# An attention network's kernel: weight preparation moved into the attention blocks, and other places for the second layer's side work

## The chip, the cores and the metric

The kernel runs on one core of a Trainium2 chip. The metric is the time of one execution on the device, in microseconds (us).

## What is computed

Four sequences of 512 tokens with 256 features pass two layers. Each layer has an attention part and a feed forward part, and each part is `x = x + norm(part(norm(x)))`. All is float32; products are made from split operands (below).

```python
# layer 0, attention: 32 heads, 8 key heads of 64, 16 + 16 of each key's 64 features rotated
q = rope(x @ q_w.T);  k_rot = rope(x @ kr_w.T)
c = x @ down_w.T;     k_rest = c @ upk_w.T;   v = c @ upv_w.T
# layer 0, feed forward: a shared one and the best 2 of 8 experts
# layer 1, attention: 16 heads, keys and values from 64 latent features
q = x @ Wq;  kv = x @ Wkv_a;  c = rmsnorm(kv[:64]) * w;  k_rot = rope(kv[64:])
k, v = split((c @ Wkv_b).reshape(..., 128 + 128))
out = softmax(mask(q @ k.T) * scale) @ v @ Wo
# layer 1, feed forward: silu(x @ gate) * (x @ up) @ down
```

## The kernel before

Tokens lie on the 128 partitions; x stays in SBUF for the whole program. To multiply with float32 precision in the fast format, every operand is split into a high part, which ScalarE rounds (`ACT.Copy`), and a low part, which VectorE subtracts; TensorE then makes three products.

The program is a row of blocks with a barrier between them: constants, `split_weights` (L124) for layer 0, attention 0, feed forward 0, `split_weights` for layer 1, attention 1, feed forward 1. Within a block each engine has its own queue in program order, and semaphores join them.

`split_weights` loads factors of weights, multiplies pairs of them on TensorE (the folds, L208), so that the attention needs no second product for each token, and splits the results: ScalarE at L182 and L185, VectorE at L192 and L197. In layer 0 there are 2 loaded pieces and 4 folds; x is loaded only when the factors have landed (L174). In layer 1 there are 4 pieces and 12 folds: 4 for the query weights, split in two, and 8 for the output weights, kept whole.

`attention` (L1109) runs one list of steps on all engines, from `attention_steps` (L921): a prologue for the first sequence's input (statistics of the norm at L98, "center"; its application at L118, "norm"; transposes "xT" at L1595; keys, queries and their rotation at L1621, L1471 and L1310; for layer 1 the norm of the latent features, "cnorm", L1493 to L1504), then an opening, a loop over the middle sequences and a final one. A sequence has 4 pairs (layer 0) or 2 pairs (layer 1) of head groups, and a pair has 20 units: a block of scores (L1694), exponentials on ScalarE (L1375, L1377), the low part on GpSimd (L1315), and, two units later, the product with the values (L1707).

Between the units stands the side work, at places that a table written out by hand gives, `SLOTS`: 9 means behind unit 9's scores, 9.5 behind the value product that follows them. "tops" are products for the rows' maxima (L1659), which VectorE reduces (L1522 in layer 1). "row" is the transpose of such maxima (L1670); VectorE copies them, and a DMA of SyncE (L1747) brings them into the operand that the next units of that row need. The pair's units 0 and 1 need row 0, 2 to 5 row 1, 6 to 11 row 2, 12 to 19 row 3. "sums" brings the inverse sums of the pair before from DRAM and scales its output; "oproj" projects it (L1718); "y_first" and "y_rest" normalize the sequence before and add it to x. "early" is the next sequence's input work.

In the feed forward (L356) a tile is 128 hidden units; feed forward 0 has 14 of them for each sequence, and SyncE's queue has only the loads of weights, all at the beginning.

## Time and profile before

| | |
|---|---|
| median of 3 runs | 2251.81 us (2245.93 to 2256.64) |
| the profiled execution | 2249.43 us, of which the span from first to last instruction 2247.6 |
| mean granted TensorE clock | 0.938 |
| busy: TensorE, weight loads | 1911.9 us (85%), 1374.9 us (61%) |
| busy: VectorE, ScalarE, GpSimd | 1309.6 us (58%), 1114.0 us (50%), 907.5 us (40%) |
| DMA | 67.52 MB, mean 30 GB/s |

Shares of busy time are means over stages with different limits, so the stages are read one by one. In the rows below a line of the timeline has the start, the length, the engine, the line of the code, the operation, what is written from what, and in brackets how long the engine was idle before it and on whom it waited. PE is TensorE, PEld its weight loads, DVE VectorE, ACT ScalarE, POOL GpSimd, SPq SyncE's issues of DMAs. The clock is the share of 2.4 GHz that was granted to TensorE; it has two levels, 1.0 and 0.5. L12 is line 12 of the kernel before.

### The profile page before, as it was taken

The numbers are of one execution on the slowest core, as the hardware profiler recorded it, in microseconds if no ns is written. First come the engines' busy times: TensorE is split into PE (matmuls) and PEld (weight loads), VectorE is DVE, ScalarE is ACT, GpSimd is POOL, SyncE is SP. The second block draws the span as 40 slices with busy tenths as digits, with TensorE's granted clock in tenths as the row PEclk, the third lists the DMA queues.
The fourth block names the chain that finished last, engine by engine and source line by source line (L and its number), as shares of the span: only waits on it lengthen the run. The fifth ranks groups of instructions, "written<-read, shape, count | busy, mean of one in ns | idle before, by whom it ended". The sixth has DMA issues, their size and how long they took to land. (4 is left out here: it accounts for less than half of the span.)

```text
span 2247.6 us, 28420 instructions
## 1 busy us (share of the span) xinstructions
PE 1911.9 (85%) x8231; PEld 1374.9 (61%) x8231; DVE 1309.6 (58%) x2927; ACT 1114.0 (50%) x2102; POOL 907.5 (40%) x756
## 2 busy tenths in 40 slices
PE   3799879898898889896899895689999898997897
PEld 2566556565565556564577674566676576665676
DVE  4566656666676656763765653455456456544665
ACT  2377656676576656675322221146455354465222
POOL 2376646566466646664000000234345245343000
PEclk7799999999999999998999997689999999998999
DMA  2001101110101101013200002000000000002100
GB/s 91 19 16 40 35 28 42 37 40 21 50 31 39 35 25 49 29 31 87 69 8 1 0 0 110 7 1 11 11 21 21 5 17 20 11 11 59 36 20 19
DMA packets 37535, 67.52 MB, mean 30 GB/s; under 512 B 13072, under 2 KB 16144, under 8 KB 37008
## 3 DMA queue, kind: packets, MB, share of 16 engines
q1 hardware_dynamic: 37392, 65.83, 9.3%
q8 instruction: 63, 1.03, 0.2%
q14 instruction: 80, 0.66, 0.1%
HBM read 62.53 MB, written 2.88 MB: 29 GB/s over the span
## 5 line engine op out<-in xcount | busy, mean ns | idle before, releaser
L1315 POOL TENSOR_TENSOR a_probs_l<-a_probs,a_probs_h 128x512 fp32r<-128x512 f32 x480 | 632.5, 1321 | 662.6 <-PE a_pv L1707 376.6
L1375 ACT ACTIVATE a_probs_h<-a_score 128x512 fp32r<-128x512 f32 x480 | 287.5, 599 | 387.3 <-PE a_score L1694 381.2
L1377 ACT ACTIVATE a_probs<-a_score 128x512 f32<-128x512 f32 x480 | 285.6, 595 | 21.3 <-POOL a_probs_l L1315 21.1
L1659 PE MATMUL a_top<-a_keyh,a_qa 128*128 128x128 f32 (+3 forms) x768 | 254.8, 407 | 45.3 <-DVE a_mcol L1517 34.5
L1522 DVE TENSOR_REDUCE a_mcol<-a_top 128x2 f32<-128x512 f32 (+3 forms) x272 | 171.1, 656 | 118.5 <-PE a_top L1663 74.4
L1707 PE MATMUL a_pv<-a_probs_h,a_Vh 128*128 128x512 f32 x480 | 227.6, 474 | 9.7 <-POOL a_probs_l L1315 9.7
L1694 PE MATMUL a_score<-a_qa,a_keyh 128*128 128x512 f32 x480 | 202.2, 421 | 11.3 <-DMA a_mrow<-a_mrow 6.9
L1659 PEld LDWEIGHTS a_top<-a_keyh,a_qa 128*128 128x128 f32 x768 | 153.5, 209 | 84.2 <-DVE a_mcol L1517 55.0
L516 ACT ACTIVATE f_sg<-f_gate 128x512 f32<-128x512 f32 x88 | 52.6, 598 | 295.8 <-PE f_gate L697 295.8
L1707 PE MATMUL a_pv<-a_probs_l,a_Vh 128*128 128x512 f32 x480 | 193.6, 403 | 0.0
L1707 PE MATMUL a_pv<-a_probs_h,a_Vl 128*128 128x512 f32 x480 | 193.4, 403 | 0.0
L1310 POOL TENSOR_TENSOR a_rot<-a_rot,a_crossed 128x512 f32<-128x512 f32 (+2 forms) x160 | 159.0, 1000 | 65.1 <-DVE a_crossed L1475 64.8
L1517 DVE CUSTOM_DVE_ANT_0 a_top<-a_top,layer_mask_row 128x384 f32<-128x384 f32 (+1 forms) x256 | 157.8, 640 | 46.5 <-PE a_top L1659 41.2
L1386 ACT ACTIVATE a_drow<-a_pv 1x512 f32<-1x512 f32 x192 | 113.2, 590 | 130.2 <-PE a_pv L1707 126.0
L111 POOL TENSOR_TENSOR f_out_rstd<-f_out_var,all_minus_half 128x4 f32<-128x4 f32 x10 | 13.0, 1305 | 375.9 <-DVE f_out_var L106 375.9
L1393 ACT ACTIVATE t_out<-a_pv 64x256 f32<-64x256 f32 x384 | 145.5, 379 | 6.9
L622 DVE TENSOR_TENSOR f_hf<-f_sg,f_up 128x512 f32<-128x512 f32 x88 | 60.4, 686 | 119.5 <-PE f_misc L771 79.7
L1694 PE MATMUL a_score<-a_mrow,a_keyl 65*128 65x512 f32 x320 | 129.8, 405 | 0.0
L1707 PEld LDWEIGHTS a_pv<-a_probs_h,a_Vh 128*128 128x128 f32 x480 | 94.3, 196 | 38.0 <-POOL a_probs_l L1315 19.2
L1694 PEld LDWEIGHTS a_score<-a_qa,a_keyh 128*128 128x128 f32 x480 | 93.7, 195 | 38.2 <-issue 17.3
L1471 DVE TENSOR_TENSOR a_rot<-a_misc,all_cos 128x512 f32<-128x512 f32 (+2 forms) x144 | 74.7, 519 | 68.7 <-PE a_misc L1621 59.5
L1548 DVE TENSOR_TENSOR t_out<-t_out,a_rtile 128x512 f32<-128x512 f32 x88 | 88.9, 1010 | 43.9 <-DMA a_rtile<-a_recips 43.1
(234 smaller groups left out, 4217.1 us busy)
## 6 DMA issues: line engine op xcount, KB each, us to landing
a_rtile<-a_recips SPq DMA_DIRECT2D x176, 128.0 KB, 2.9
f_stage<-in_f_weights SPq DMA_DIRECT2D x22, 384.0 KB, 3.3
a_wq_raw<-in_a_query SPq DMA_DIRECT2D x16, 512.0 KB, 3.5
t_wo<-in_a_out SPq DMA_DIRECT2D x16, 512.0 KB, 3.5
a_rowsums<-a_drow SPq DMA_DIRECT2D x192, 2.0 KB
t_out<-a_recips SPq DMA_DIRECT2D x4, 512.0 KB, 6.1
a_w_factor<-in_a_nope SPq DMA_DIRECT2D x1, 2048.0 KB, 8.0
a_w_factor<-in_a_wo SPq DMA_DIRECT2D x1, 2048.0 KB, 14.2
```

Source lines behind the costliest of these rows:

```text
L1310: nc.gpsimd.tensor_tensor(dst, dst, at(crossed, r % 2 * CW, (64, heads), (1, 64)), ALU.add).then_inc(rotated, 1)
L1315: nc.gpsimd.tensor_tensor(probs_l[:, i % 2, :], probs[:, i % WHOLE, :], probs_h[:, i % 3, :].bitcast(F32), ALU.subtract).then_inc(lows_rea ...
L1375: nc.scalar.activation(probs_h[:, i % 3, :], score[i % 2][:], ACT.Exp, scale=scale)
L1377: nc.scalar.activation(probs[:, i % WHOLE, :], score[i % 2][:], ACT.Exp, scale=scale).then_inc(probs_ready, 1)
L1386: nc.scalar.activation(drow[32 * slot:32 * slot + 1, :], bank[sums_at:sums_at + 1, :], ACT.Copy).then_inc(drow_done, 1)
L1393: ins = nc.scalar.activation(dst, v[:, odd::2, :], ACT.Copy)
L1517: nc.vector.tensor_tensor_reduce(bank, bank, w["mask_row"][:, 4 * P - n:4 * P], 1.0, MASKED, ALU.add, ALU.max, mcol[:, q, heads[0]:heads[0 ...
L1522: nc.vector.tensor_reduce(mcol[:, q, heads[0]:heads[-1] + 1], v, AX.X, ALU.max).then_inc(top_free, 1)
L1548: nc.vector.tensor_tensor(o, o, r, ALU.mult).then_inc(scaled, 1)
L1659: ins = nc.tensor.matmul(topb[i % 2][:, c * n:(c + 1) * n], qa[:, p % 2, h, q * P:(q + 1) * P], kh, start=not shared, stop=not latent and ...
L1694: ins = nc.tensor.matmul(bank[:], st, mv, start=(t == 0), stop=(t == len(terms) - 1))
L1707: ins = nc.tensor.matmul(pvb[group % 2][:], vals(V, h, k), e, start=(k == 0 and t == 0), stop=(k == q and t == 2))
```

## The change

- Layer 0: the blocks of constants and of `split_weights` are gone. x is the first DMA, then come the factors, the rope weights and the constants, all issued by attention 0's SyncE queue into memory that is still free. Splits ("wsplit") and folds ("fold") are steps of the prologue (`early_prepared`), and the constants are cast in two steps of VectorE.
- Layer 1: the factors are loaded by feed forward 0's SyncE queue during its last sequence, each when the tiles whose weights lie there have been used. The attention's tiles lie in the same memory (`lent_memory`). The folds and splits are again steps of the prologue. GpSimd's memsets in both prologues wait until the norm has been applied.
- Layer 1's `SLOTS` have other places for all side work.

The core of the diff:

```diff
+            if lent and out is None:
+                for t, dst, src in lent["loads"]:
+                    sp.wait_ge(dn_done, (NSEQ - 1) * NT + t + 3)
+                    sp.dma_start(dst, src).then_inc(lent["landed"], 16)
...
     (True, 0): {
-        "row0": [17],
-        "row1": [19],
+        "row0": [18.5],
+        "row1": [19.5],
         "row2": [4],
-        "row3": [9],
-        "sums": [0, 3, 3, 6, 6, 8, 8, 10, 10, 12],
-        "y_first": [15, 15, 15],
-        "oproj": [13, 14],
-        "query": [2, 3, 4, 5, 6, 7, 8, 9],
-        "queryT": [11, 11, 12, 12, 13, 13, 14, 14],
-        "tops0": [16, 16],
-        "tops1": [17, 17, 18, 18],
-        "tops2": [0, 1, 1, 2, 2, 3, 3, 3],
-        "tops3": [5, 5, 6, 6, 7, 7, 8, 8],
+        "row3": [10],
+        "sums": [1, 1, 1.5, 4, 4.5, 6.5, 8.5, 8.5, 8.5, 13],
+        "y_first": [17.5, 17.5, 17.5],
+        "oproj": [14.5, 14.5],
+        "query": [4.5, 5, 5, 7, 7, 7.5, 8, 9.5],
+        "queryT": [10, 10, 11, 11, 12.5, 13, 13.5, 14.5],
+        "tops0": [16, 17],
+        "tops1": [17.5, 18, 18.5, 18.5],
+        "tops2": [0, 0, 1, 1, 2, 3, 3, 3.5],
+        "tops3": [4, 4, 6, 6.5, 7, 7, 8, 9.5],
     },
     (True, 1): {
-        "row2": [4],
-        "row3": [9],
-        "sums": [3, 5, 6, 8, 8, 10, 10, 12, 12, 14],
-        "early": [0, 1, 2, 3, 4, 4, 5, 5, 7, 9, 10, 11, 11, 12, 12, 13, 14, 14, 16, 16, 17, 17, 18, 18, 19, 19],
-        "y_rest": [11, 14],
-        "oproj": [17, 18],
-        "tops2": [0, 1, 1, 2, 2, 3, 3, 3],
-        "tops3": [5, 5, 6, 6, 7, 7, 8, 8],
+        "row2": [4.5],
+        "row3": [11],
+        "sums": [2, 2, 5.5, 7.5, 8.5, 11.5, 13, 14.5, 16.5, 18.5],
+        "early": [0, 1, 2, 2.5, 4, 4, 4.5, 4.5, 6.5, 9, 10.5, 10.5, 10.5, 11.5, 11.5, 13, 13.5, 13.5, 15, 15.5, 16.5, 16.5, 17, 18.5, 18.5, 19],
+        "y_rest": [10, 13],
+        "oproj": [19, 19.5],
+        "tops2": [0.5, 0.5, 1, 1.5, 2, 3.5, 3.5, 4],
+        "tops3": [4.5, 4.5, 5.5, 5.5, 6, 8.5, 9, 10.5],
...
+    def early_prepared():
+
+        center, norm = [lambda: add("center")], [lambda: add("norm")]
+        xT = [lambda k=k: add("xT", k, ring="m") for k in range(KD)]
+        keys = [lambda j=j: rope("key", j) for j in range(TT)]
+        split = [lambda i=i: add("wsplit", i) for i in range(prep[0])]
+        fold = [lambda i=i: add("fold", i) for i in range(prep[1])]
+        if not latent:
+            return ([lambda: add("constants")] + center + split + fold[:2] + norm + fold[2:] + [lambda: add("tables")] +
+                    xT + query_weights(0) + keys + [lambda h=h: add("keyT", h, ring="m") for h in range(NKV0 // 2 - 1)] +
+                    [lambda: add("hold", NKV0 // 2 - 1, ring="m")] + query(0) + queryT(0))
+        queries = query(0)
+        return (center + split[:2] + fold[:2] + norm + xT + split[2:3] + fold[2:4] + keys + [lambda: add("cnorm")] +
+                fold[4:] + split[3:] + queries[1::2][:2] + [lambda: add("hold", 0, ring="m")] + queries[1::2][2:] + queries[0::2] + queryT(0))
...
+                            pool.wait_ge(const_made, 1)
                         norm.power(nc, pool, nx)
...
                     if kind == "norm" and steps is prologue:
+                        if prep:
+
+                            pool.wait_ge(xn_ready, 1)
...
+                    if kind == "wsplit":
+                        raw, hi, _ = pieces[args[0]]
+                        if args[0] == 0:
+                            act.wait_ge(*(prep["landed"] if latent else (pieces_in, 32)))
+                        nc.scalar.activation(hi, raw, ACT.Copy).then_inc(weight_high, 1)
...
+                    if kind == "constants":
+                        nc.vector.memset(const["minus_half"][:], -0.5).then_inc(const_made, 1)
+                        nc.vector.memset(w["mask_row"][:, 0:3 * P], 0.0)
+                        dve.wait_ge(x_first, 16)
...
+                    if kind == "tables":
+                        dve.wait_ge(const_in, 7 * 16)
+                        nc.vector.tensor_copy(w["identb"][:], ident[:])
+                        nc.vector.tensor_copy(w["mask_row"][:, 3 * P:4 * P], stores["mask_q"])
+                        nc.vector.tensor_copy(w["mask_k"][:], stores["mask_k"]).then_inc(const_made, 1)
+                    if kind == "wsplit":
+                        raw, hi, lo = pieces[args[0]]
+                        if lo is None:
+                            continue
+                        dve.wait_ge(weight_high, highs["wsplit", args[0]])
+                        nc.vector.tensor_tensor(lo, raw, hi.bitcast(F32), ALU.subtract).then_inc(weight_low, 1)
...
+                    if kind == "fold":
+                        t, = args
+                        if t == 0:
+                            pe.wait_ge(*(prep["landed"] if latent else (factors_in, 48)))
+                        if 2 <= t < NSPLIT + 2:
+                            pe.wait_ge(weight_low, lows["fold", t - 2])
+                        elif t >= NSPLIT + 2:
+                            pe.wait_ge(weight_high, highs["fold", t - 2])
+                        for part, col, n, stat, mov, start, stop in folds[t][0]:
+                            ins = nc.tensor.matmul(pvb[t % 2][part:part + stat.shape[1], col:col + n], stat, mov,
+                                                   start=start, stop=stop)
+                        ins.then_inc(fold_ready, 1)
+                    if prep and steps is prologue and not latent:
+                        if kind == "xT" and args[0] == 0:
+                            pe.wait_ge(const_in, 7 * 16)
+                        if kind == "top" and args[:2] == (0, 0) and args[2][0] == 0:
+                            pe.wait_ge(const_made, 2)
+                    if prep and steps is prologue and kind == "key" and args[0] == 0:
+                        pe.wait_ge(weight_low, lows["wsplit", 0] if latent else len(lows))
+                    if prep and steps is prologue and latent and kind == "query" and args[-1] == TT:
+                        pe.wait_ge(weight_low, len(lows))
+                    if prep and steps is prologue and latent and kind == "top" and args[:2] == (0, 0) and args[2][0] == 0:
+                        pe.wait_ge(weight_high, highs["wsplit", len(pieces) - 1])
...
+            if latent:
+                sp.wait_ge(lent["landed"], 16 * len(lent["loads"]))
+                sp.dma_start(w["norm_w"][:], a["norm_w"]).then_inc(lent["landed"], 16)
+            if not latent and prep:
+                sp.dma_start(*prep["x"]).then_inc(x_first, 16)
+                for dst, src in prep["factors"](spare):
+                    sp.dma_start(dst, src).then_inc(factors_in, 16)
+                for dst, src in prep["raw"](spare):
+                    sp.dma_start(dst, src).then_inc(pieces_in, 16)
+                for name in ("ident", "kcos", "ksin"):
+                    sp.dma_start(flat(w["tables"][name]), a[name]).then_inc(const_in, 16)
...
+        "loads": [(0, wo, a["a1_wo"]), (5, nope, a["a1_nope"]), (7, bk, a["a1_bk"]), (7, bv, a["a1_bv"]),
+                  (10, rope, a["a1_rope"]), (10, key, a["a1_key"]), (11, mask, a["mask_q"])],
```

`pe.wait_ge` and `act.wait_ge` on "landed" guard the first fold and the first split of layer 1. The 7 loads of `lent_memory` hold 2048 (wo), 2048 (nope), 512, 512 (bk, bv), 1024, 128 (rope, key) and 64 KB (mask). The norm's own scale is loaded by attention 1's SyncE.

## Rows read from the trace of the kernel before

**Rows 1.** By stretch: length, busy PE, PEld, DVE, ACT, POOL (count), clock, DMA share, GB/s.

```profile
1385.80:1424.50 38.70, 20.52 (x96) 16.04 (x96) 5.94 (x16) 8.08 (x16) 0.00 (x0) 0.54 0.44 169
...
1479.40:2057.00 577.60, 535.09 (x2498) 386.64 (x2498) 311.70 (x720) 297.76 (x577) 261.37 (x236) 0.97 0.05 14
...
1719.00:1739.00 20.00, 17.38 (x72) 14.00 (x73) 13.70 (x40) 6.57 (x13) 9.85 (x11) 0.91 0.15 41
...
1401.60:1421.00 19.40, 18.20 (x82) 15.45 (x84) 5.64 (x11) 6.23 (x12) 0.00 (x0) 0.50 0.12 39
```

**Rows 2.** Timeline of the opening; columns: start, length, engine, line, work.

```profile
0.76 0.41 SPq L1912 DMA_DIRECT2D const_stage<-in_ident  x1
...
7.36 0.33 SPq L166 DMA_DIRECT2D a_w_factor<-in_a_down  x1
...
13.69 5.91 PE L208 MATMUL a_w_fold<-a_w_factor 128*128 128x256 f32 x12 [13.69 <-DMA a_w_factor<-in_a_upv]
...
20.14 1.98 PE L208 MATMUL a_w_fold<-a_w_factor 128*128 128x512 f32 x4 [0.55 <-DVE a_wkeyl L197]
...
28.66 4.58 DVE L118 TENSOR_SCALAR a_rot<-all_x,a_in_mv,a_in_rstd 128x256 f32<-128x256 f32 x4 [1.20 <-POOL a_in_rstd L111]
...
33.38 1.94 PE L1595 MATMUL a_misc<-all_ident,a_rot 128*128 128x128 f32 x8 [11.25 <-DVE a_rot L118]
...
36.83 0.77 PE L1621 MATMUL a_misc<-a_wkeyh,a_xTh 128*128 128x512 f32 x1 [1.51 <-DVE a_xTl L1433]
```

**Rows 3.** The page's list of DMA issues.

```profile
a_w_factor<-in_a_wo SPq DMA_DIRECT2D x1, 2048.0 KB, 14.2
```

**Rows 4.** Timeline of VectorE around the seam between the layers.

```profile
1331.95 1.38 DVE L118 TENSOR_SCALAR f_y<-f_y,f_out_mv,f_out_rstd 128x256 f32<-128x256 f32 x4
...
1362.06 0.69 DVE L622 TENSOR_TENSOR f_hf<-f_sg,f_up 128x512 f32<-128x512 f32 x1 [2.29 <-PE f_misc L771]
...
1366.43 0.69 DVE L622 TENSOR_TENSOR f_hf<-f_sg,f_up 128x512 f32<-128x512 f32 x1 [2.29 <-PE f_misc L771]
...
1384.33 1.43 DVE L680 TENSOR_TENSOR all_x<-all_x,f_y 128x256 f32<-128x256 f32 x4
...
1424.56 1.40 DVE L98 BATCH_NORM_STATS2 a_in_stats<-all_x 128x6 f32<-128x256 f32 x4 [0.60 <-PEq L141]
...
1427.71 3.81 DVE L118 TENSOR_SCALAR a_rot<-all_x,a_in_mv,a_in_rstd 128x256 f32<-128x256 f32 x4 [1.12 <-POOL a_in_rstd L111]
```

**Rows 5.** Timeline of TensorE behind the seam.

```profile
1401.62 7.09 PE L208 MATMUL a_w_fold<-a_w_factor 128*128 128x64 f32 x32 [22.78 <-DMA a_w_factor<-in_a_wo]
...
1418.03 5.38 PE L208 MATMUL a_w_fold<-a_w_factor 128*64 128x256 f32 x28 [0.36 <-DVE a_wqueryl L197]
...
1435.11 0.44 PE L1621 MATMUL a_misc<-a_wkeyh,a_xTh 128*128 128x128 f32 x1 [1.50 <-DVE a_xTl L1433]
...
1444.88 1.09 PE L1630 MATMUL a_misc<-all_ident,a_rot 128*128 128x128 f32 x4 [4.42 <-DVE a_csq L1504]
...
1445.62 0.78 PE L1621 MATMUL a_misc<-a_wqueryh,a_xTh 128*128 128x512 f32 x1
...
1460.36 1.07 PE L1639 MATMUL a_misc<-all_ident,a_rot 128*128 128x128 f32 x8 [1.76 <-POOL a_rot L1310]
```

**Rows 6.** Timeline of TensorE in the second attention layer: two of its long waits.

```profile
1570.32 0.27 PE L1670 MATMUL a_misc<-all_ident,a_mcol 128*8 128x128 f32 x1 [3.14 <-DVE a_mcol L1522]
...
1749.02 1.97 PE L1639 MATMUL a_misc<-all_ident,a_rot 128*128 128x128 f32 x8 [2.34 <-POOL a_rot L1310]
```

**Rows 7.** Timeline of all engines in sequence 2, pair 1: VectorE's rows.

```profile
1875.24 0.42 DVE L1493 TENSOR_TENSOR a_csq<-a_rot 128x256 f32<-128x256 f32 x1
...
1880.29 1.28 DVE L1522 TENSOR_REDUCE a_mcol<-a_top 128x1 f32<-128x512 f32 x2
```

**Rows 8.** Timeline of TensorE in the first layer: a row of maxima and who waits.

```profile
1021.89 0.27 PE L1670 MATMUL a_misc<-all_ident,a_mcol 128*8 128x128 f32 x1
...
1026.83 0.47 PE L1694 MATMUL a_score<-a_qa,a_keyh 128*128 128x512 f32 x1 [3.28 <-DMA a_mrow<-a_mrow]
```

## What the change does to the time, predicted

> **What bounds the kernel now.** I read the busy time by stretch first. Inside the second attention layer's loop, 1479.4 to 2057, TensorE is busy 535.1 of 577.6 us at a granted clock of 0.97 [rows 1]: it is the bound there, and only 42.5 us of visible idle time and the clock's dips are to be had from another order of the work. Around the two openings it is the other way. TensorE starts its first weight product at 13.69, and then sits 11.25 us until the normalized input is there, at 33.38 [rows 2]. Between the layers, from 1385.8 to 1424.5, TensorE is busy 20.5 us at a clock of 0.54, VectorE 5.9 and the DMA engines move 169 GB/s [rows 1]: nothing of the second layer's own input work runs. VectorE's last row of the feed forward ends at 1385.76 (1384.33 + 1.43) and its first of the attention starts at 1424.56 [rows 4]. These are chains, not throughput, so what they lose is lost from the span.
>
> The sum is made against the profiled execution, 2249.43 us (span 2247.6); the median of the runs shown, 2251.81, is 2.4 above it, and the result may move by as much with no cause.
>
> **Part 1, the first layer's opening.** Before: constants, their wait, a block end; factors; x only after these; a block end; statistics. After: one block that issues x first, then the factors, the rope weights, the constants. The first DMA is issued at 0.76. From the first factor's issue at 7.36 to the first product at 13.69 pass 6.3 us for 1 MB [rows 2]. Now x (0.5 MB) stands ahead of it. Its price lies between one issue more (0.5 us) and half of 6.3 (half the bytes, 3.2 us); I take 1.6, so products start at 0.8 + 6.3 + 1.6 = 8.7, say 9 (7.6 to 10.3). The products take 13.69 to 22.12 (20.14 + 1.98), 8.4 us, and end at 17.4. Statistics and reciprocal root hide in this. The normalization (4.58 us at 28.66, beside GpSimd's memsets; 1.38 us alone, at 1331.95) comes on VectorE between products 1 and 2, and the memsets now wait for it [rows 2, 4]. Behind product 3 come its subtraction, three casts of constants, and the transposes with their splits: 33.38 to 36.83 is 3.45 us [rows 2], and I add 0.2 for the casts. The first key product starts at 9 + 8.4 + 3.6 = 21.0 instead of 36.8: 15.8 gained (14.5 to 17.2). The first key matmul now takes 0.77 us and stands behind the long idle time [rows 2]; without that the keys may meet the full clock, worth 0 to 2.5 us, and I take 1.5. The memsets of the values move beside VectorE's splits, which read one operand from PSUM; I cost them at nothing, because their result is first needed long behind, at the first row of maxima. The seven DMAs of constants and the query weights queue behind, and are needed only at 17.5 and 20. Sum: **17.3 us** (14 to 20).
>
> **Part 2, the seam.** The factors (6.2 MB) are loaded during the last sequence of the feed forward, into weights whose tiles are used up. The largest, 2 MB, landed 14.2 us after its issue with 3 MB ahead of it in the queue [rows 3], and has now some 50 us, as one tile takes 4.37 us (1362.06 to 1366.43) [rows 4]. The last ones wait for tiles 10 and 11 of 14, so more than 9 us remain before 1385.76 for 1.2 MB. SyncE has nothing behind them in that block. With the waits gone, statistics start at 1385.8 + 0.6 = 1386.4 instead of 1424.56: 38.2 us earlier. But the products are not gone; they stand in TensorE's queue ahead of, and between, the transposes, keys and queries. Products 0 and 1 take 7.09 us (1401.62) [rows 5]; with one copy and one subtraction of 0.7 each VectorE comes to the normalization 8.4 us after the start, not 3.15 (1424.56 to 1427.71) [rows 4]: +5.2. The normalization takes 1.38 instead of 3.81, as the memsets wait for it: -2.4 [rows 4]. Products 2 and 3, again 7.1 us, stand between transposes and keys, where TensorE waited 1.50 anyway (1435.11) [rows 5]: +5.6. The eight products for the output weights, 5.38 us, fill the 4.42 us in which TensorE waited for the latent norm (1444.88) [rows 5]: +1.0. From there the chain is the old one: queries at 1445.62, their transposes at 1460.36 [rows 5]. The norm's scale is a late DMA, but is asked for 25 us after its issue. Sum: 38.2 - 5.2 + 2.4 - 5.6 - 1.0 = **28.8 us** (26 to 31).
>
> TensorE's granted clock was 0.50 from 1401.6 to 1421, the lower level of 1.2 GHz, although it was busy 18.2 of 19.4 us with these products [rows 1]. The Trainium skill (TensorE: Matmul & The Clock Gate, Part 1) says that sustained activity releases the throttle; this trace disagrees for these small products.
>
> **Part 3, the side work's places in the second layer.** The same instructions, so only waits change.
> - In pair 1 the latent norm's steps (place 7) hold VectorE from 1875.24 until it reaches the reductions of maxima at 1880.29 [rows 7], and TensorE waits for these 3.14, 3.04 and 3.04 us in three sequences (the first at 1570.32) [rows 6]. The stretch around the second has a clock of 0.91 [rows 1]: 0.09 x 20 = 1.8 us more each. The norm goes to 6.5, the last maxima to 10.5, their transpose to 11. I take all of it: 9.2 + 5.2 = -14.4.
> - That transpose now stands one block ahead of the block that needs it. In the first layer such a row took 4.94 us from its transpose to the score (1021.89 to 1026.83), 3.28 of them idle [rows 8]. Two query products and one value product (about 3.5 us) lie between: a wait of 0 to 3.3, I take 1.0, three times: +3.0.
> - The same for row 0 of the next pair (17 to 18.5), four times 1.2: +4.8. The statistics of the sequence before (y_first) move from 15 to 17.5, next to maxima that VectorE must reduce: 1.2 three times: +3.6. Both prices of 1.2 are my estimates, of the size of the line above.
> - TensorE's wait of 2.34 for the rotated queries (1749.02, two such) [rows 6]: the residual moves from 14 to 13, away from half of the queries; I take half of it and one dip of the clock: -4.
> - The output projections move to the end of pair 1 (17, 18 to 19, 19.5): their loads of sums get more room, and they cover the end's waits, which the last key split gives back. I put it at 0 (-4 to +4).
>
> Sum: **-7.0 us** (-22 to +8), as these waits interact.
>
> **The rivals.**
> - A, the forecast: 2249.4 - 17.3 - 28.8 - 7.0 = 2196.3, within 2186 to 2206. Chance 0.58, in which 0.05 is for the seam's products 0 to 3 meeting the full clock, which would save up to half of their 14.2 us: 2189. The clock of 0.50 speaks against it. That is where the page of the Trainium skill on the clock gate, named above, would put it.
> - B, the new places clear the long waits and most short ones: -25 instead of -7, more than half of the 42.5 idle, with the dips: 2178 (2170 to 2186). For it: the waits are on an engine busy 312 of 578 us [rows 1], so they are only a matter of order. Chance 0.17.
> - C, the late rows of maxima cost their DMA's full way: 3.3 instead of about 1.1 at seven places, +15: 2211 (2206 to 2222). For it: 3.28 was seen. Against it: more work lies between here. Chance 0.18.
> - D, the seam doesn't do what it says, because factors aren't there: 1386 to 1401.6 would come back, +15: 2212. Chance 0.04.
> - E, slower: the loads into the feed forward's memory slow each of its last 14 tiles. To undo 53 us a tile would have to take over 4.37 + 53/14 = 8.2 us; at 8.5 the time is 2254. For it: these are the only loads of this size beside a busy TensorE. Against it: no wait of TensorE on this page's rows is put down to a transfer beside it. Chance 0.02; the hundredth left is for small misses that sum to no change. The Trainium skill (SBUF — State Buffer, SBUF: two separate sides) says that a DMA and the engines' accesses don't slow each other; by it E has no price.
>
> **How the numbers follow.** The predicted time is A's, 2196. Down to 2180 and up to 2213 leaves out about 0.1 on each side (the deeper part of B, the upper part of C, half of D, and E). 0.5% is 11 us, about what a measurement of this kernel tells from no change; all cases but E lie beyond it: faster 0.97, same 0.01, slower 0.02.
>
> **What would show it.** Part 1: the first product at about 9, the first key product at 21, the normalization at 1.4 us. Part 2: statistics 0.6 us behind the feed forward's last row, no DMA wait, products 0 and 1 taking 7 us at a clock of 0.5, and the first query product 30 us behind the statistics. Part 3: no wait of 3 us for the maxima in pair 1, waits of about 1 us for the moved rows, and a loop 7 us shorter. I'm wrong if the loop's part is outside -22 to +8, or the products run at another rate.

## The result and the profile after

| | before | after |
|---|---|---|
| median | 2252.2 us (2245.93 to 2256.64) | 2188.89 us (2184.62 to 2189.01) |
| profiled execution, its span | 2249.43, 2247.6 us | 2188.83, 2187.0 us |
| mean granted clock | 0.938 | 0.945 |
| busy TensorE | 1911.9 us (85%) | 1911.8 us (87%) |

The ratio is 0.9716 (95% interval 0.969 to 0.9742). The forecast was 2196, range 2180 to 2213. TensorE's busy time is unchanged in the sum, so all of the gain is idle time in the sum; but that hides 8.3 us less busy time in the loop, 2.9 less at the seam, and 11.0 more in the two feed forwards (7.9 and 3.1), below.

I cut both spans at the same four events: first statistics of a feed forward, last residual row of the first feed forward, first score product of the second layer, first statistics of the second feed forward.

| stretch | before | after | difference | predicted |
|---|---|---|---|---|
| start to first feed forward | 1049.73 | 1034.38 | -15.35 | -17.3 |
| first feed forward | 336.03 | 340.10 | +4.07 | no term |
| seam, up to the first score | 93.68 | 64.86 | -28.82 | -28.8 |
| second attention's loop | 582.34 | 559.39 | -22.95 | -7.0 |
| second feed forward to the end | 185.82 | 188.27 | +2.45 | no term |
| sum | | | -60.6 | -53.1 |

**The opening.** The timeline of the changed kernel; VectorE, GpSimd and TensorE.

```profile
8.13 6.58 PE L1677 MATMUL a_pv<-t_out 128*128 128x256 f32 x12 [8.13 <-DMA t_out<-in_a_upv]
...
14.89 1.37 DVE L118 TENSOR_SCALAR a_rot<-all_x,a_in_mv,a_in_rstd 128x256 f32<-128x256 f32 x4
15.03 1.98 PE L1677 MATMUL a_pv<-t_out 128*128 128x512 f32 x4 [0.32 <-DVE a_wkeyl L1490]
...
17.21 2.67 POOL L1351 MEMSET a_Vl<- 128x3072 f32 x1
...
18.30 1.66 DVE L1477 CAST all_identb<-all_ident 128x128 bf16<-128x128 f32 x1
18.43 1.60 DVE L1478 CAST layer_mask_row<-t_out 128x128 bf16<-128x128 f32 x1
19.95 0.21 DVE L1479 CAST all_mask_k<-t_out 128x128 bf16<-128x128 f32 x1
20.08 1.27 DVE L1511 TENSOR_TENSOR a_xTl<-a_misc,a_xTh 128x512 fp32r<-128x512 f32 x2
...
21.50 0.77 PE L1726 MATMUL a_misc<-a_wkeyh,a_xTh 128*128 128x512 f32 x1 [3.61 <-DVE a_xTl L1511]
```

Against [rows 2]: the first product is at 8.13 instead of 13.69, the normalization takes 1.37 instead of 4.58, the idle time of 11.25 is gone, and the key product stands at 21.50 instead of 36.83. What was not in the sum: two casts of 128x128, where the third takes 0.21 at 19.95, stand for 1.6 us each, side by side, and end just behind GpSimd's memset (17.21 + 2.67 = 19.88); and TensorE waits 3.61 in front of the key product, which still takes 0.77.

**The seam.** VectorE's rows, then TensorE's, of one timeline; then two stretches by engine: length, busy PE, PEld, DVE, ACT, POOL (count), clock, DMA share, GB/s.

```profile
1373.05 1.43 DVE L683 TENSOR_TENSOR all_x<-all_x,f_y 128x256 f32<-128x256 f32 x4
1375.09 1.40 DVE L98 BATCH_NORM_STATS2 a_in_stats<-all_x 128x6 f32<-128x256 f32 x4 [0.61 <-PEq L368]
...
1383.29 1.37 DVE L118 TENSOR_SCALAR a_rot<-all_x,a_in_mv,a_in_rstd 128x256 f32<-128x256 f32 x4
...
1374.95 7.06 PE L1677 MATMUL a_pv<-lent_raw 128*128 128x64 f32 x32 [7.39 <-PEq L368]
1384.80 1.94 PE L1700 MATMUL a_misc<-all_ident,a_rot 128*128 128x128 f32 x8 [2.79 <-DVE a_rot L118]
...
1404.68 0.73 PE L1726 MATMUL a_misc<-lent_low,a_xTh 128*128 128x512 f32 x2
...
1420.43 1.06 PE L1744 MATMUL a_misc<-all_ident,a_rot 128*128 128x128 f32 x8 [1.76 <-POOL a_rot L1359]
```

```profile
1374.50:1413.20 38.70, 33.70 (x158) 28.45 (x159) 18.98 (x59) 9.17 (x18) 8.46 (x14) 0.63 0.01 1
1375.00:1391.00 16.00, 13.21 (x62) 13.05 (x62) 8.97 (x22) 5.21 (x8) 3.98 (x6) 0.50 0.01 2
```

Against [rows 4, 5] and the first row of [rows 1]: statistics stand 0.61 behind the last row, not 38.8; the products wait for the end of the block (PEq) and for no DMA; the normalization starts 8.2 behind the statistics (predicted 8.4), the first query product, at 1404.68, 29.6 behind them (predicted 30); the first transpose of queries, at 1420.43, was at 1460.36. In the same 38.7 us the busy time of TensorE is 33.7 instead of 20.5. The clock was at its lower level through the products.

**The loop.** The whole stretch by engine, before and after, columns as above:

```profile
1479.44:2061.78 582.34, 536.41 (x2502) 387.09 (x2501) 311.70 (x721) 299.24 (x580) 262.64 (x237) 0.97 0.05 14
```

```profile
1439.34:1998.73 559.39, 528.12 (x2502) 382.03 (x2501) 320.08 (x720) 299.07 (x580) 262.24 (x237) 0.98 0.05 15
```

It is 22.95 us shorter, of which 8.3 is busy time (536.41 to 528.12, the same 2502 products at a clock of 0.98 instead of 0.97) and 14.7 idle time. The list of TensorE's waits in this stretch; columns: who waited, for whom, total us, times, longest. Before, then after:

```profile
PE a_misc L1670 <- DVE a_mcol L1522: 15.0, 10, 3.1
PE a_top L1659 <- DVE a_mcol L1522: 6.1, 11, 2.8
PE a_misc L1639 <- POOL a_rot L1310: 4.7, 2, 2.3
...
PE a_misc L1672 <- DVE a_qb L1452: 2.5, 3, 0.8
PE a_misc L1639 <- DVE t_yT L1553: 2.1, 6, 0.3
...
PE a_pv L1707 <- POOL a_probs_l L1315: 2.0, 4, 1.1
```

```profile
PE a_misc L1726 <- DVE a_rot L1560: 6.0, 4, 2.0
PE a_misc L1775 <- DVE a_mcol L1602: 5.8, 7, 0.9
PE a_top L1764 <- DVE a_keyl L1524: 4.1, 3, 1.4
PE a_top L1764 <- DVE a_mcol L1602: 3.3, 3, 2.7
...
PE a_score L1799 <- DMA a_mrow<-a_mrow: 2.0, 1, 2.0
```

L1670 became L1775, L1659 L1764, L1639 L1744, L1621 L1726. The three waits of 3 us for the maxima are gone (longest now 0.9), and their line fell from 15.0 to 5.8: the 9.2 us of idle time that the prediction's term for them has. So the other 5.5 us of idle time are short waits: the products for maxima waited 6.1 and now 3.3, and the last three lines of the list before do not appear any more, while the wait for VectorE's copy of rotated queries (L1560) is new, 6.0. Of the waits of about 1 us for the moved rows, only one for a row's DMA appears, 2.0.

### The profile page after: what moved, and what is told of

The parts are those of the page before. It is cut to its first block and busy times, and to the rows that moved or that the text cites. A ratio compares the mean times of both kernels' runs of the same rounds, so it can differ in the third digit from the quotient of the medians.

```text
span 2187.0 us, 28376 instructions
## 1 busy us (share of the span) xinstructions
PE 1911.8 (87%) x8231; PEld 1371.2 (63%) x8231; DVE 1310.0 (60%) x2918; ACT 1113.0 (51%) x2102; POOL 908.3 (42%) x756
## 5 line engine op out<-in xcount | busy, mean ns | idle before, releaser
L1364 POOL TENSOR_TENSOR a_probs_l<-a_probs,a_probs_h 128x512 fp32r<-128x512 f32 x320 | 425.4, 1334 | 332.8 <-ACT a_probs L1435 164.9
L1364 POOL TENSOR_TENSOR lent_high<-a_probs,lent_high 128x512 fp32r<-128x512 f32 x160 | 207.9, 1299 | 284.6 <-ACT a_probs L1435 180.1
L1433 ACT ACTIVATE a_probs_h<-a_score 128x512 fp32r<-128x512 f32 x320 | 191.8, 599 | 237.0 <-PE a_score L1799 232.2
L1764 PE MATMUL a_top<-a_keyh,a_qa 128*128 128x512 f32 (+3 forms) x512 | 167.8, 405 | 34.5 <-DVE a_mcol L1597 33.8
L1433 ACT ACTIVATE lent_high<-a_score 128x512 fp32r<-128x512 f32 x160 | 95.7, 598 | 144.8 <-PE a_score L1799 143.1
L1812 PE MATMUL a_pv<-a_probs_h,a_Vh 128*128 128x512 f32 x320 | 152.0, 475 | 7.7 <-POOL a_probs_l L1364 7.6
L1799 PE MATMUL a_score<-a_qa,a_keyh 128*128 128x512 f32 x320 | 136.8, 427 | 9.8 <-DMA a_mrow<-a_mrow 5.9
L1764 PEld LDWEIGHTS a_top<-a_keyh,a_qa 128*128 128x128 f32 x512 | 100.7, 208 | 69.7 <-DVE a_mcol L1597 56.4
L1812 PE MATMUL a_pv<-a_probs_l,a_Vh 128*128 128x512 f32 x320 | 128.3, 401 | 0.0
L1812 PE MATMUL a_pv<-a_probs_h,a_Vl 128*128 128x512 f32 x320 | 128.1, 400 | 0.0
L1812 PE MATMUL a_pv<-lent_high,a_Vh 128*128 128x512 f32 x320 | 114.3, 439 | 0.2
```

The costliest lines, as they stand in the source:

```text
L1364: nc.gpsimd.tensor_tensor(probs_l[:, i % 2, :], probs[:, i % WHOLE, :], probs_h[:, i % 3, :].bitcast(F32), ALU.subtract).then_inc(lows_rea ...
L1433: nc.scalar.activation(probs_h[:, i % 3, :], score[i % 2][:], ACT.Exp, scale=scale)
L1764: ins = nc.tensor.matmul(topb[i % 2][:, c * n:(c + 1) * n], qa[:, p % 2, h, q * P:(q + 1) * P], kh, start=not shared, stop=not latent and ...
L1799: ins = nc.tensor.matmul(bank[:], st, mv, start=(t == 0), stop=(t == len(terms) - 1))
L1812: ins = nc.tensor.matmul(pvb[group % 2][:], vals(V, h, k), e, start=(k == 0 and t == 0), stop=(k == q and t == 2))
```

## The experiments

Two theories of the loop were open: the new places give all of its 23 us (rival B's mechanism), or they give 7 and the rest comes from buffers or factors that lie elsewhere. For the two feed forwards: where their weights lie, or the loads beside them, or neither. The stretches of all runs stand in the table; each from one profiled execution, cut as above.

| kernel | opening, layer 0 | feed forward 0 | seam | loop | feed forward 1 |
|---|---|---|---|---|---|
| e1 old places | 1033.19 | 335.99 | 64.84 | 583.92 | 187.96 |
| e2 before, new places | 1049.02 | 332.67 | 93.56 | 557.10 | 184.75 |
| e3 before, weights first | 1051.27 | 336.14 | 93.39 | 582.11 | 188.09 |
| e4 before, new opening | 1036.71 | 332.35 | 93.84 | 582.17 | 185.73 |
| e6 before, pair 1 | 1049.82 | 332.82 | 93.52 | 562.14 | 188.00 |
| e7 before, norm step | 1048.96 | 332.96 | 93.79 | 578.75 | 185.74 |
| e10 before, norm and sums | 1047.98 | 335.78 | 93.59 | 565.79 | 186.36 |
| e8 row 0 back | 1037.87 | 338.83 | 64.81 | 559.41 | 188.08 |
| e9 casts later | 1028.69 | 337.18 | 64.76 | 559.10 | 188.17 |
| e5 halves exchanged | 1032.24 | 337.14 | 64.85 | 559.19 | 188.08 |
| e11 casts and residual | 1031.29 | 337.30 | 64.80 | 564.12 | 190.09 |
| e12 loads at the end | 1032.56 | 337.16 | 83.08 | 557.73 | 187.67 |

**e1_old_places**: the changed kernel with both of the second layer's tables of places from the kernel before.

```diff
     (True, 0): {
-        "row0": [18.5],
+        "row0": [17],
...
     (True, 1): {
-        "row3": [11],
+        "row3": [9],
...
```

> The changed kernel with the second layer's two tables of places taken back to the old ones; opening, seam and lent memory stay changed. Theory T1 (the places alone are worth what the loop lost between the two traces, 22.95 us, through the waits behind the latent norm and the clock dips that follow them): 2188.9 + 23 = 2212 us, ratio to the kernel before 0.982, and the three waits of 3 us for the maxima of pair 1 are back. Theory T2 (the places are worth the 7 us of the prediction, the rest of the loop's gain comes from buffers lying elsewhere or from the factors' earlier work): 2196 us, ratio 0.975, with a loop some 16 us shorter than the 582.3 us of before.

Measured: 2212.76 us, ratio 0.9839 (0.9818 to 0.986), loop 583.9, and the long waits are back (15 us in all for the maxima's transposes, longest 3.1):

```profile
PE a_misc L1775 <- DVE a_mcol L1602: 14.9, 10, 3.1
```

**e2_new_places_only**: the same edit from the other side, on the kernel before.

```diff
     (True, 0): {
-        "row0": [17],
+        "row0": [18.5],
...
     (True, 1): {
-        "row3": [9],
+        "row3": [11],
...
```

> The kernel before with the second layer's new places and nothing else. T1: loop 559 us instead of 582, total 2252.2 - 23 = 2229 us, ratio 0.990. T2: 2245 us, ratio 0.997.

Measured: 2226.77 us, ratio 0.9901 (0.988 to 0.9922), loop 557.1, that is -25.2. T1 holds from both sides (-25.2 and -24.5): the places are worth the loop's whole gain, and nothing else of the change shortens it. With the rest of the change the loop is 1.6 us longer at the old places (583.92 against 582.34) and 2.3 at the new ones (559.39 against 557.10); no run looks for the cause of that.

**e4_opening_only**: the kernel before with the first layer's new block alone (its prologue, its loads and the weight steps; no lent memory, old places).

```diff
-    run(early())
+    run(early() if prep is None else early_prepared())
...
-        split_weights(nc, "a0", jobs, [(a["a0_down"], [P, KD, D]), (a["a0_upk"], [P, KD, 256]),
...
+        prep = {"counts": (2, 4), "make": make, "x": (x[:, 0:TT, :], a["x"][:, 0:TT, :]),
...
```

> The kernel before with the first layer's opening as one block and nothing else: no lent memory, no seam, old places. By the difference of the two traces up to the first feed forward, 15.35 us less: 2237 us, ratio 0.993. By the prediction's term 17.3 less: 2235. If the opening also lengthens the first feed forward by 4 us (rival to P and Q), 2241 us and a tile period of 4.43 us.

Measured: 2233.4 us, ratio 0.9934 (0.9909 to 0.9959); the stretch up to the feed forward 13.0 us shorter, the feed forward 332.35, not longer. Over all runs the new opening (after, e1, e4, e5, e8, e12) ends at 1032.24 to 1037.87, the old one (before, e2, e3, e6, e7, e10) at 1047.98 to 1051.27: the means are 1034.5 and 1049.5, 15.0 apart. One execution is uncertain by 2 to 3 us here. The medians of e4 and of the kernel before beside it (2249.3) are 15.9 apart.

**e9_casts_later**: the three casts of constants behind the key products.

```diff
-            return ([lambda: add("constants")] + center + split + fold[:2] + norm + fold[2:] + [lambda: add("tables")] +
-                    xT + query_weights(0) + keys + [lambda h=h: add("keyT", h, ring="m") for h in range(NKV0 // 2 - 1)] +
+            return ([lambda: add("constants")] + center + split + fold[:2] + norm + fold[2:] +
+                    xT + query_weights(0) + keys + [lambda: add("tables")] + [lambda h=h: add("keyT", h, ring="m") for h in range(NKV0 // 2 - 1)] +
```

> The changed kernel with VectorE's three casts of constants behind the key products instead of ahead of the splits of x. Theory: they cost 1.9 us on the way to the first key product, since they run beside POOL's memsets, and the idle time before it (3.61 us) is what lets the granted clock drop. So the split xTl starts at 18.4 instead of 20.1, the key product at 19.7 instead of 21.5, and if the shorter idle time keeps the clock, the keys end some 3 us earlier in all: total 2186 us, ratio 0.9705 (span to the first feed forward 1031.5 instead of 1034.4). Rival: the split itself then runs beside the memset and is slowed as the casts were (1.6 us instead of 0.6): the key product gains 0.8 us or less.

Measured: 2182.77 us, ratio 0.9702 (0.9679 to 0.9726), which overlaps that of the changed kernel; but the stretch's 1028.69, and 1031.29 in e11 with the same opening, are below all of the six above, by 4.5 as a mean. Its timeline:

```profile
16.64 2.67 POOL L1351 MEMSET a_Vl<- 128x3072 f32 x1
...
17.72 1.28 DVE L1511 TENSOR_TENSOR a_xTl<-a_misc,a_xTh 128x512 fp32r<-128x512 f32 x2
...
19.15 0.47 PE L1726 MATMUL a_misc<-a_wkeyh,a_xTh 128*128 128x512 f32 x1 [1.83 <-DVE a_xTl L1511]
...
26.94 1.30 POOL L1359 TENSOR_TENSOR a_rot<-a_rot,a_crossed 128x512 f32<-128x512 f32 x1 [0.21 <-DVE a_crossed L1553]
27.04 1.29 DVE L1478 CAST layer_mask_row<-t_out 128x128 bf16<-128x128 f32 x1
```

The key product is 2.35 earlier, and takes 0.47 instead of 0.77. The two splits, which read PSUM, take 0.64 each beside the memset, as they do behind it in the changed kernel: the rival falls. A cast from SBUF to SBUF, moved, is again slow (1.29) beside GpSimd's addition, and ends with it (27.04 + 1.29 against 26.94 + 1.30). The Trainium skill (SBUF — State Buffer, SBUF: two separate sides) says that VectorE, in its modes that use two ports, which a cast can enter, and GpSimd share a pair of ports, and that the instruction which starts first holds the pair until its end. The trace agrees: 1.6 and 1.29 us in place of 0.21, each up to the end of GpSimd's instruction. The rest of the gain goes with the granted clock; first the changed kernel's stretch of keys, then e9's:

```profile
20.80:27.60 6.80, 6.10 (x14) 4.84 (x15) 3.70 (x7) 0.00 (x0) 1.27 (x1) 0.50 0.00 0
```

```profile
19.15:25.50 6.35, 6.12 (x24) 4.24 (x24) 5.31 (x13) 0.00 (x0) 2.76 (x4) 1.00 0.00 0
```

In the changed kernel the keys ran at the lower level, behind 3.61 us of idle time; in e9, behind 1.83, at the upper one. All key products took from 21.50 to 30.19 there, 8.7 us, and from 19.15 to 25.47 here, 6.3. But the length of the wait doesn't settle it. e1, e4, e5, e8 and e12 have the changed kernel's opening and its 3.61 us, and in all five the first key product took 0.47. The stretch from 22 to 29 us of e5, behind 3.61 us of idle time, then of e11 (below), behind 1.83:

```profile
22.00:29.00 7.00, 4.92 (x20) 3.22 (x18) 5.63 (x16) 0.00 (x0) 4.29 (x4) 1.00 0.00 0
```

```profile
22.00:29.00 7.00, 5.85 (x19) 4.07 (x17) 5.35 (x15) 0.00 (x0) 3.84 (x3) 0.79 0.00 0
```

e8, e1, e4 and e12 have 0.76, 0.76, 0.77 and 0.76 there. So e9 shows what the casts cost in waiting (3.61 against 1.83 us, as in e11), and not that they bring the lower clock: the level that the keys meet differs between executions.

**e6_pair1_only**: the kernel before with the new table of pair 1.

```diff
-        "row3": [9],
-        "sums": [3, 5, 6, 8, 8, 10, 10, 12, 12, 14],
-        "early": [0, 1, 2, 3, 4, 4, 5, 5, 7, 9, 10, 11, 11, 12, 12, 13, 14, 14, 16, 16, 17, 17, 18, 18, 19, 19],
-        "oproj": [17, 18],
-        "tops3": [5, 5, 6, 6, 7, 7, 8, 8],
+        "row3": [11],
+        "sums": [2, 2, 5.5, 7.5, 8.5, 11.5, 13, 14.5, 16.5, 18.5],
+        "early": [0, 1, 2, 2.5, 4, 4, 4.5, 4.5, 6.5, 9, 10.5, 10.5, 10.5, 11.5, 11.5, 13, 13.5, 13.5, 15, 15.5, 16.5, 16.5, 17, 18.5, 18.5, 19],
+        "oproj": [19, 19.5],
+        "tops3": [4.5, 4.5, 5.5, 5.5, 6, 8.5, 9, 10.5],
...
```

> The kernel before with the new places of pair 1 alone (latent norm 7 to 6.5, last maxima to 10.5, their transpose to 11, sums, projections at the end). Theory S (the gain of 25 us stems from the step around the latent norm, which lies in pair 1, as the prediction's term of 14.4 says, plus the short waits of that pair): loop 582.3 - 18 = 564, total 2233 us, ratio 0.992. Rival M (the gain is spread evenly over both pairs' small waits): loop 570, total 2238 us, ratio 0.995. Rival L (the prediction's: late rows of pair 0 cost 8.4 us, so pair 1 alone gains more than both): loop 554, total 2222 us, ratio 0.988.

Measured: 2231.18 us, ratio 0.9922 (0.9901 to 0.9944), loop 562.1, that is -20.2 of the 25.2: S. Pair 0's table gives the other 5.

**e7_norm_step_only**: in pair 1 only the latent norm 7 to 6.5, the last maxima and their transpose, which is the step that the prediction priced.

```diff
-        "row3": [9],
+        "row3": [11],
-        "early": [0, 1, 2, 3, 4, 4, 5, 5, 7, 9, 10, 11, 11, 12, 12, 13, 14, 14, 16, 16, 17, 17, 18, 18, 19, 19],
+        "early": [0, 1, 2, 3, 4, 4, 5, 5, 6.5, 9, 10, 11, 11, 12, 12, 13, 14, 14, 16, 16, 17, 17, 18, 18, 19, 19],
-        "tops3": [5, 5, 6, 6, 7, 7, 8, 8],
+        "tops3": [4.5, 4.5, 5.5, 5.5, 6, 8.5, 9, 10.5],
```

> The kernel before with three edits in pair 1: latent norm 7 to 6.5, the list of the last maxima, their transpose 9 to 11. The prediction prices this at -14.4 + 3.0 = -11.4: loop 571 us, total 2239 us, ratio 0.995, no wait of 3 us for the maxima left. If the row costs nothing either: loop 568, ratio 0.994. If the three waits only move to another place: loop 579 to 583, ratio 0.999 to 1.000.

Measured: 2250.56 us, ratio 1.0001 (0.999 to 1.0011); loop 578.75, -3.6. That is the third outcome by the total; the loop, 0.25 below its 579 to 583, says the same. The timeline of e7 where the first long wait was:

```profile
1567.93 1.38 DVE L1548 TENSOR_TENSOR t_out<-t_out,a_rtile 128x512 f32<-128x512 f32 x1 [1.58 <-DMA a_rtile<-a_recips]
...
1570.29 0.68 DVE L1522 TENSOR_REDUCE a_mcol<-a_top 128x1 f32<-128x512 f32 x1
...
1571.12 0.27 PE L1670 MATMUL a_misc<-all_ident,a_mcol 128*8 128x128 f32 x1 [2.27 <-DVE a_mcol L1522]
```

VectorE's queue is in order: at place 10 a scaling of sums waits 1.58 us for the DMA of its factors, takes 1.38, and the last maximum stands behind it and 1.1 us of the queries' rotation (the rows left out here). That load can't start before the scaling ahead of it has freed the one buffer. TensorE's wait for it is 2.27 instead of 3.14 [rows 6].

**e10_norm_step_and_sums**: e7 with the new places of the same pair's sums and output projections.

```diff
-        "sums": [3, 5, 6, 8, 8, 10, 10, 12, 12, 14],
+        "sums": [2, 2, 5.5, 7.5, 8.5, 11.5, 13, 14.5, 16.5, 18.5],
-        "oproj": [17, 18],
+        "oproj": [19, 19.5],
```

> The kernel before with the three edits of e7 in pair 1 and, with them, the new places of that pair's sums (load and scaling of the row sums) and of its output projections. In e7 the wait for the maxima was still 2.27 us three times, with VectorE held by a scaling that waited 1.58 us for its DMA (the sums' places 8 to 10). Theory V (the long waits are VectorE's queue: norm and scalings together in front of the maxima; either alone leaves the wait): wait gone, loop from 578.8 to 565, total 2234 us, ratio 0.993, most of what pair 1's whole table gives (562.1). Rival W (the rest lies in the other lists: transposes of keys, queries, y): loop 574 to 578, ratio 0.998.

Measured: 2232.84 us, ratio 0.9927 (0.9903 to 0.9951), loop 565.8, 13.0 below e7. The time is V's; of V's "either alone leaves the wait" the runs show only the half of e7, as no kernel has the new sums with the norm at its old place. And e10 moves the output projections too, so it prices them and the sums together. The stretch of the loop by engine, e7, e10:

```profile
1475.71:2054.46 578.75, 533.36 (x2502) 384.71 (x2501) 317.92 (x720) 299.22 (x580) 262.27 (x237) 0.98 0.05 14
```

```profile
1477.35:2043.14 565.79, 528.79 (x2502) 381.04 (x2501) 313.19 (x721) 298.96 (x580) 262.41 (x237) 0.99 0.05 15
```

4.6 of the 13.0 are busy time (clock 0.99 instead of 0.98). Its list of waits has the maxima's transposes at 5.8 us, longest 0.9; in e7 they stood at 12.8:

```profile
PE a_misc L1670 <- DVE a_mcol L1522: 5.8, 7, 0.9
```

**e8_row0_back**: the late places of pair 0 taken back.

```diff
-        "row0": [18.5],
+        "row0": [17],
-        "y_first": [17.5, 17.5, 17.5],
+        "y_first": [15, 15, 15],
-        "tops0": [16, 17],
+        "tops0": [16, 16],
```

> The changed kernel with the first maxima of the next pair (tops0), their transpose (18.5 to 17) and the statistics of the sequence before (17.5 to 15) taken back in pair 0. The prediction prices the moves at +4.8 + 3.6: the loop would get 8.4 shorter, 551 us, total 2181 us, ratio 0.968. Theory N (the late places cost nothing, as enough work lies between): loop 557 to 561, 2187 to 2191, ratio 0.972. Rival G (the late places are part of the gain): loop over 564, ratio over 0.974.

Measured: 2184.47 us, ratio 0.9698 (0.9678 to 0.9718); loop 559.41 against 559.39, and the list of waits is that of the changed kernel. N holds: the moves that the prediction priced at +8.4 cost nothing.

**e3_weights_first**: the kernel before, with the split weights allocated ahead of the stage's other buffers, as in the changed kernel; so the weights lie lower and all the others higher.

```diff
         m = Names(nc, ctx, tag)
+        wl = m.sb("wl", [P, NT, TW], F32R)
+        wh = m.sb("wh", [P, NT, TW], F32R)
         norm = Norm(m, const, "in", before)
...
-        wh = m.sb("wh", [P, NT, TW], F32R)
-        wl = m.sb("wl", [P, NT, TW], F32R)
```

> The kernel before, with the split weights of both feed forwards allocated ahead of their other buffers, low part below high part, as they lie in the changed kernel; no lent memory, no added loads. Theory P (where the buffers lie in SBUF sets the tile period): periods of 4.43 and 4.20 us in the two feed forwards instead of 4.37 and 4.08, feed forwards 4 and 2.5 us longer, total 2258 to 2259 us, ratio 1.003. Rival Q (the added loads, or something else of the changed kernel): periods stay 4.37 and 4.08, total 2252 us, ratio 1.000.

Measured: 2254.75 us, ratio 1.0025 (1.001 to 1.0039). The two feed forwards of e3 by engine:

```profile
1051.30:1387.40 336.10, 288.96 (x1211) 220.14 (x1211) 200.12 (x421) 91.75 (x149) 13.03 (x13) 0.95 0.08 23
2062.90:2251.00 188.10, 157.55 (x664) 121.33 (x664) 105.14 (x251) 47.55 (x81) 11.75 (x9) 0.93 0.11 34
```

TensorE is busy 289.0 and 157.6 us, with no load of the second layer beside it; e4, with the old allocation, has 284.2 and 154.6 for the same products. In the first feed forward busy time alone doesn't prove it, as it varies with the clock: the old allocation has 283.9 to 286.5 in before, e2, e4, e6 and e7, but 289.0 in e10 (clock 0.94), and the new one 288.6 to 294.4. The period of a tile proves it, read here from one tile's product on VectorE (L622) to the next. e3, then e10:

```profile
1359.12 0.69 DVE L622 TENSOR_TENSOR f_hf<-f_sg,f_up 128x512 f32<-128x512 f32 x1 [2.35 <-PE f_misc L771]
1363.55 0.69 DVE L622 TENSOR_TENSOR f_hf<-f_sg,f_up 128x512 f32<-128x512 f32 x1 [2.34 <-PE f_misc L771]
```

```profile
1360.07 0.69 DVE L622 TENSOR_TENSOR f_hf<-f_sg,f_up 128x512 f32<-128x512 f32 x1 [2.29 <-PE f_misc L771]
1364.43 0.69 DVE L622 TENSOR_TENSOR f_hf<-f_sg,f_up 128x512 f32<-128x512 f32 x1 [2.29 <-PE f_misc L771]
```

It is 4.43 us in e3 and in all seven kernels with lent memory, and 4.37 in the six with the old allocation. In the second feed forward the period of an undisturbed tile is 4.20 against 4.08, and the busy time 157.5 to 158.6 against 153.7 to 155.6. Both periods are P's, so P holds; the total, 2254.75, is below P's 2258. The lengths vary with the clock of each execution, so I take means by the table: first feed forward 333.8 in the six kernels with the old allocation (332.35 to 336.03), 337.5 in the eight with the new one (335.99 to 340.10), 3.7 more; second one 186.1 and 188.3, 2.2 more (e6, at 188.00, lies outside its set). e1 has the loads and the length of e3 (335.99, 336.14), and the period is the same with the loads beside the tiles and without them, so the loads cost nothing that shows.

**e5_memory_swapped**: the two halves of the lent memory exchanged.

```diff
-        "memory": (high, low), "landed": m.sem("landed"),
+        "memory": (low, high), "landed": m.sem("landed"),
```

> The changed kernel with the two halves of the lent memory exchanged (high parts of the feed forward's weights below the low parts, in the order of the kernel before); the rest as it is. Theory O (the order of the two arrays costs TensorE 2 per cent in the feed forwards: busy 289 to 294 us instead of 284 to 287, and 158 instead of 155 in the second): busy time back to 284 to 287 and 155 us, total 2183 us, ratio 0.969. Rival X (it is the place of the other buffers, which all lie above the lent memory now): busy 289 to 294 and 158 us as before the exchange, total 2188 us, ratio 0.972.

Measured: 2185.16 us, ratio 0.9712 (0.969 to 0.9735).

```profile
1032.20:1369.40 337.20, 291.78 (x1211) 222.34 (x1211) 199.99 (x421) 91.90 (x149) 13.07 (x13) 0.94 0.14 42
```

Busy 291.8, and a tile's period still 4.43: the order of the halves is not the cause. Whether it is that the weights lie lower or that the other buffers lie higher, and which of these, wasn't tried.

**e12_loads_at_end**: the seam's one block kept, its loads issued only behind the feed forward's last residual.

```diff
-                    sp.wait_ge(dn_done, (NSEQ - 1) * NT + t + 3)
+                    sp.wait_ge(x_done, NSEQ)
```

> The changed kernel with the second layer's loads issued behind the last residual of the first feed forward instead of during its last sequence; the one block at the seam stays. In the kernel before, 15.6 us lay between the first such issue (1386.03) and the first product (1401.62); in the changed one products start at 1374.95, 0.5 us behind the feed forward's last row, and TensorE waits 2.79 us for the normalization behind the first two. Theory: products start 15.1 us later, the normalization is then ready, so the seam is 12.3 to 15.1 us longer: 77 to 80 us instead of 64.9; total 2201 to 2204 us, ratio 0.978. Then the early loads carry half of the seam's gain and the overlapping of statistics, products and queries the other half. Rival Y (the block's order hides the loads as well): seam 65 to 70 us, ratio 0.972 to 0.974. As to the first feed forward: if the loads beside it cost nothing, its length stays within 336 to 340 us.

Measured: 2198.49 us, ratio 0.9774 (0.9727 to 0.9821); seam 83.08, 18.2 longer.

```profile
1369.75 0.33 SPq L829 DMA_DIRECT2D t_out<-in_a_wo  x1
...
1388.54 7.09 PE L1677 MATMUL a_pv<-lent_raw 128*128 128x64 f32 x32 [25.73 <-DMA lent_raw<-in_mask_q]
...
1396.90 1.37 DVE L118 TENSOR_SCALAR a_rot<-all_x,a_in_mv,a_in_rstd 128x256 f32<-128x256 f32 x4
1398.42 1.94 PE L1700 MATMUL a_misc<-all_ident,a_rot 128*128 128x128 f32 x8 [2.79 <-DVE a_rot L118]
```

The products start 18.8 behind the first issue instead of 15.6, as the block waits for all seven loads and not for the four factors. And the 2.79 us in front of the transposes stay: the normalization stands in VectorE's queue behind the first products' subtractions, not behind its own input, so my credit of up to 2.8 was wrong. The early loads carry 18.2 of the seam's 28.8 us, the rest of the change there (the one block, and the memsets behind the normalization) 10.6. The first feed forward, now without loads beside it, took 337.16, within the 336 to 340 expected.

**e11_casts_and_residual**: e9, and the residual from 13 to 14.

```diff
-        "y_rest": [10, 13],
+        "y_rest": [10, 14],
```

> The changed kernel with the casts of constants behind the key products (as in e9) and the residual of the sequence before moved from 13 to 14 in pair 1, behind the last query products: VectorE's 5.2 us for it held two banks, and TensorE waited 2.03 and 0.95 us for the queries' splits in two sequences. Theory: those waits (6.0 us in all) go, and one dip of the clock with them: loop 559.1 to 553, total 2177 us, ratio 0.967. Rival: the residual then holds the banks ahead of the transposes of queries at 15, and the wait only moves: loop 557 to 561, ratio 0.970.

Measured: 2187.09 us, ratio 0.9703 (0.9672 to 0.9735); loop 564.12, 5.0 longer.

```profile
PE a_misc L1744 <- DVE a_qb L1530: 6.0, 2, 3.0
...
PE a_misc L1726 <- DVE a_rot L1560: 1.9, 2, 1.0
```

The wait for VectorE's copy of the queries fell from 6.0 to 1.9, and twice 3.0 us came in front of the queries' transposes: the wait moved, and the loop of this one execution is longer than the rival's 557 to 561. Its other executions go down to 2177.32, so how much longer is open. Of the kernels run, none is measurably better than the changed one; e9 has the lowest median.

## Why the prediction was right or wrong

- **The seam, -28.8**, came out at -28.82; the stretch is 64.8 to 64.9 in every kernel with the change but e12, and 93.4 to 93.8 in every one without. Its parts hold too: products of 7.06 us at a clock of 0.5, the normalization 8.2 behind the statistics at 1.37, the first query product 29.6 behind them. e12 shows how it divides, which the prediction didn't say.
- **The opening, -17.3**, was -15.35 here and -15.0 as a mean. The key product came 15.33 earlier, where the sum had 15.8, so most of the miss is "the keys may meet the full clock ... I take 1.5": here they stayed at the lower level. In the five other kernels with this opening they started at the upper one, so this term turns on the execution. The step "I cost them at nothing", for the memsets, held for the splits and failed for the casts, where "0.2 for the casts" was 1.8: e9 shows it by moving the casts, and the wait falls from 3.61 to 1.83. The first product at 8.13 instead of 9 paid for part of it.
- **The places, -7.0**, were -22.95, outside the -22 to +8 that I gave, and so wrong by the sign that I had named. The mechanism named, VectorE's queue in front of the maxima, was right, and the 9.2 us of long waits went, but three steps failed. "I take all of it: -14.4", put down to the latent norm alone, was -3.6 with its transpose's cost (e7), as a scaling of sums that waits for its DMA stands in the same queue; with sums and output projections moved it was -16.6 (e10), with the whole of pair 1 -20.2 (e6), with pair 0 -25.2 (e2). Whether the sums without the norm would have done it was not run. The late rows, +3.0, +4.8 and +3.6, cost 2.0 at most: e8 measures 0.0 for the latter two, and for the first a single wait of 2.0 us for a row's DMA stands in the list. And the short waits, of which only the one for rotated queries and the output projections had a term, gave 5.5 us of idle time in the sum. [rows 8], from which I had the 3.28, were from another layer. Rival B, "the new places clear the long waits and most short ones: -25", is what the loop did.
- **No term for the feed forwards**: I took them as unchanged and they cost 6.5 us. e3 shows by the tiles' periods (4.43 for 4.37, 4.20 for 4.08) that where the buffers lie lengthens them, and the means over all runs put this at 3.7 + 2.2 = 5.9; the rest is within what one execution varies by. Rival E's loads were not the cause: the period is 4.43 with them and without.
- The misses sum to -16.0 (loop) + 1.95 (opening) + 6.5 (feed forwards) = -7.5: 2196.3 - 7.5 = 2188.8. The total is nearer than its parts, as they were off in opposite directions. That is luck: with the loop's miss alone it would have been 2180.3, at the lower end of the range.

## What to carry to other kernels

A wait of the bounding engine for an in-order queue belongs to everything that stands in that queue: before you price the removal of one step, read what takes its place ahead of the awaited instruction, above all one that itself waits for a DMA. Price a reordering without new work also from the whole idle time plus the clock that idle time costs (here 14.7 and 8.3 us of a loop with 45.9 us of idle time): that is an upper bound, while the removal of one step of several at the same place can give almost nothing (e7, 3.6 of 16.6). When memory is lent from one stage to another, the neighbours move too: allocate the buffers so in the old kernel, and look at the busy time of the stages that the change doesn't mean to touch.

## What the runs showed of the hardware

- Matmuls of the same shapes and count take longer when the stage's buffers lie elsewhere in SBUF: a tile of the first feed forward 4.43 us instead of 4.37, of the second 4.20 instead of 4.08, where TensorE's busy time went from 154.6 (e4) to 157.6 us (e3) at the same clock of 0.93. The order of the two weight arrays doesn't matter (e5). What does is open.
- Loads of 6.2 MB beside the feed forward left its tiles at 4.43 us (e1, with them; e3, without) and its length where it was (335.99, 336.14).
- A cast of 0.21 us took 1.6 beside a memset of GpSimd and 1.29 beside an addition; subtractions that read PSUM were not slowed beside the same memset (0.64).
- The granted clock was 0.50 from 1375 to 1391 of the changed kernel, with the first products and transposes of the seam, though TensorE was busy 13.2 of these 16 us; in [rows 1] it was busy 18.2 of 19.4 at the same level.
